# First task's operand rows picked by 0/1 matrix products, and a limit of two indirect transfers in flight in the tile loop

**Profile.** How to read it: one execution, slowest core, us unless ns; L and a number is a source line. 1 busy time by engine, 2 the same in 40 slices (tenths; PEclk the granted TensorE clock), 3 DMA queues, 4 the chain that set the end, 5 groups by cost and what they waited for, 6 DMA issues and landing times.

```text
span 427.7 us, 9436 instructions
## 1 busy us (share of the span) xinstructions
PE 402.5 (94%) x2944; PEld 235.4 (55%) x2963; DVE 318.9 (75%) x1185; ACT 268.4 (63%) x611; POOL 150.9 (35%) x244
## 2 busy tenths in 40 slices
PE   6989899999999999999999999999989999999984
PEld 3444423543534534454534444434867889999954
DVE  5769979977887888889796997445686765555646
ACT  3568466576767566775657576886655754455761
POOL 3157200081000200106648332504277575334520
PEclk9999999999999999999999999999999999999998
DMA  5145071151210400300400000592012233210136
GB/s 156 53 135 162 25 177 45 37 169 57 64 52 1 102 15 0 113 3 0 115 1 21 22 26 20 189 279 47 14 50 72 74 87 95 76 37 25 35 117 204
DMA packets 28796, 31.78 MB, mean 74 GB/s; under 512 B 4827, under 2 KB 23363, under 8 KB 28243
## 3 DMA queue, kind: packets, MB, share of 16 engines
q1 hardware_dynamic: 25959, 25.82, 21.4%
q0 software_dynamic: 2272, 4.67, 3.2%
q10 hardware_dynamic: 516, 0.69, 0.5%
HBM read 21.04 MB, written 9.85 MB: 72 GB/s over the span
## 4 chain that ended last, share of the span: by engine, by line
PE 67%; DVE 15%; DMA 6%; issue 5%; POOL 2%; ACT 2%; SPq 1%; DVEq 0%; ACTq 0%; POOLq 0%
PE oacc L1740 15%; PE sc L1716 12%; PE mx L1685 11%; PE sc L1873 6%; PE oacc L1888 6%; DVE mxp L1286 4%; DVE masked L1282 3%; PE mx L1840 2%; PE sc L1721 2%; POOL slot_rows L777 2%; PE mx L1749 2%; PE mx L1829 1%; DMA S<-negT 1%; ACT osb L950 1%; DMA S<-first_q_parts 1%
## 5 line engine op out<-in xcount | busy, mean ns | idle before, releaser
L941 ACT ACTIVATE pr<-sc 128x512 f32<-128x512 f32 (+1 forms) x295 | 156.0, 579 | 81.7 <-PE sc L1721 43.4
L1282 DVE CUSTOM_DVE_ANT_0 masked<-mx,later 128x128 f32<-128x128 f32 (+3 forms) x256 | 111.3, 485 | 13.8 <-PE mx L1685 12.9
L1685 PE MATMUL mx<-S 72*128 72x512 bf16 (+3 forms) x384 | 110.5, 328 | 7.0 <-DVE mxp L1282 2.7
L1716 PE MATMUL sc<-S 75*128 75x512 bf16 (+3 forms) x371 | 108.6, 328 | 0.8 <-DMA S<-negT 0.7
L1286 DVE TENSOR_REDUCE mxp<-mx 128x1 f32<-128x512 f32 x128 | 82.5, 684 | 20.5 <-PE mx L1685 20.1
L1740 PE MATMUL oacc<-pr,vb 128*32 128x512 f32 (+3 forms) x768 | 73.9, 493 | 0.3
L1011 ACT ACTIVATE pr<-sc,bcur 128x128 f32<-128x128 f32 x156 | 44.6, 369 | 26.7 <-PE sc L1873 26.5
L1716 PEld LDWEIGHTS sc<-S 75*128 75x128 bf16 x371 | 34.6, 97 | 46.1 <-issue 22.2
L1685 PEld LDWEIGHTS mx<-S 72*128 72x128 bf16 x384 | 33.8, 97 | 47.2 <-DVE mxp L1282 22.4
L783 POOL DMA_INDIRECT token_results<-S,xrow x39 | 39.1, 1002 | 47.8 <-DVE S L1432 44.2
L674 POOL CAST neg<-negm 128x16 bf16<-128x16 f32 x16 | 3.2, 198 | 118.9 <-DVE negm L1295 118.9
(11 more groups left out here) (294 smaller groups left out, 485.7 us busy)
## 6 DMA issues: line engine op xcount, KB each, us to landing
S<-k_parts SPq DMA_DIRECT2D x21, 192.0 KB
S<-q_parts SPq DMA_DIRECT2D x42, 96.0 KB
xrow<-slot_rows SPq DMA_DIRECT2D x39, 64.5 KB, 1.9
S<-in_we SPq DMA_DIRECT2D x1, 2048.0 KB, 9.7
S<-in_we SPq DMA_DIRECT2D x4, 512.0 KB, 10.4
parts<-token_results SPq DMA_DIRECT2D x4, 512.0 KB, 5.1
x_sb<-in_x SPq DMA_DIRECT2D x4, 256.0 KB, 4.4
out_y<-attn SPq DMA_DIRECT2D x4, 256.0 KB, 2.3
```

The source lines that it names most:

```text
L941: act.activation(pr[:, group % NBUF, h:h + n, at:at + w], src, ACT.Exp, scale=float(DK) ** -0.5).then_inc(s["exp_done"], 1)
L1282: ins = dve.tensor_tensor_reduce(masked[:, d % 2, w * m:w * m + w], unit[a][:, w * m:w * m + w], later[:, HALF - w:HALF], 1.0, LOWEST, ALU ...
L1685: ins = pe.matmul(dst[:, w * m:w * m + w], S3[0:CROSS, r3, 1, q:q + P], S3[0:CROSS, r3, 0, kk:kk + w], start=(m == 0), stop=True, skip_gro ...
L1716: ins = pe.matmul(dst[:, w * m:w * m + w], S3[0:CROSS + 3, r3, 0, kk:kk + P], S3[0:CROSS + 3, r3, 1, q:q + w], start=(m == 0), stop=True, ...
```

**Old kernel.**

| what | value |
|---|---|
| time, median of 3 runs (lowest to highest) | 433.97 us (433.31 to 434.61) |
| the profiled execution's own time | 429.5 us |
| its span | 427.7 us |
| busy: TensorE, VectorE, ScalarE, GpSimd | 402.5 (94%), 318.9 (75%), 268.4 (63%), 150.9 us (35%) |
| chain that ended last, by engine | PE 67%, DVE 15%, DMA 6%, issue 5%, POOL 2% |
| indirect sends (L777), indirect scatters (L783) | 32 of 990 ns, 39 of 1002 ns on GpSimd |

**Task.**

```
h = layernorm(x) * (1 + ca) + sa
Q, K, V = (h @ W_dq) @ W_uq, (h @ W_dkv) @ W_uk, (h @ W_dkv) @ W_uv     # 16 heads of 8
x = x + ga * (softmax(causal(Q K^T / sqrt(8))) @ V) @ W_o
h = layernorm(x) * (1 + cb) + sb
logits = relu(h @ Wr1 + br1) @ Wr2 + br2
tg, ti = top_k(softmax(logits), 2);  tg = softmax(tg / 2)
out = silu(h @ Ws1 + bs1) @ Ws2 + bs2
for e in range(8):
    out = out + sum(tg * (ti == e)) * (silu(h @ We1[e] + be1[e]) @ We2[e] + be2[e])
x = x + gb * out
```

**Patch.** For the first task, GpSimd writes six 0/1 matrices (`picks`). TensorE multiplies them with the parts that are still on the chip, so that the 72-row operands of the first half (queries and keys) come out in PSUM, and ScalarE copies them into `S3`. Stores and loads remain for the second half, whose projections are now done in the order keys, queries, and whose keys are stored and loaded after the queries. The values of the first batch (`val` 0 and 1) move from before the maxima to between them, and the 18 filler products ahead of the maxima become four. In the tile loop GpSimd waits, ahead of each send of groups 2 and 3 and each scatter, until the second last of these transfers has landed; sends of these groups signal on two semaphores in turn.

```diff
-FILL_AFTER = {9: 1, 10: 2}
+FILL_AFTER = {8: 1, 9: 2, 10: 3}
...
-BETWEEN = {(0, 6): [("xturn", 2, 0)], (0, 9): [("xturn", 3, 0)], (0, 11): [("proj", 4, 0)], (0, 14): [("proj", 5, 0)],
+BETWEEN = {(0, 3): [("val", 0, 0)], (0, 7): [("val", 1, 0)], (0, 6): [("xturn", 2, 0)], (0, 9): [("xturn", 3, 0)], (0, 11): [("proj", 4, 0)], (0, 14): [("proj", 5, 0)],
...
-        q0 = nc.dram_tensor("first_q_parts", [2, 3, DK, HQ, HALF], BF16, kind="Internal").ap()
+        q0 = nc.dram_tensor("first_q_parts", [3, DK, HQ, HALF], BF16, kind="Internal").ap()
...
         s_in = [s[f"s_in{k}"] for k in range(3)]
         rows_in = [s[f"rows_in{k}"] for k in range(XR)]
         sent = [s[f"sent{k}"] for k in range(4)]
+        sent_by = {g: (sent[g], s[f"odd_sent{g}"]) for g in (2, 3)}
         y_stored = [s[f"y_stored{k}"] for k in range(ROWS)]
         yk_in = [s[f"yk_in{k}"] for k in range(4)]
@@ -418,8 +419,11 @@
-        QK = [(b, kq, half) for b in range(B) for half in range(2) for kq in range(2)]
-        qk_bank = [bank[2], oacc[:, 0, :], oacc[:, 1, :]]
+        QK = [(0, 0, 0), (0, 1, 0), (0, 1, 1), (0, 0, 1)] + [(1, kq, half) for half in range(2) for kq in range(2)]
+        qk_bank = [bank[2], oacc[:, 0, :], mx[:, 2, :], bank[2]]
+        picks = pr[:, 0, :, :].rearrange("p h n -> p (h n)").bitcast(BF16)[:, 0:2 * 3 * HQ * CROSS].rearrange(
+            "p (s a h r) -> p s a h r", s=2, a=3, h=HQ)
+        rows_bank = [mx[:, 0:2, :], oacc[:, 0:2, :], sc[:, 0:2, :], mx[:, 0:2, :]]
         STATS = [slice(0, 4), slice(4, 8), slice(8, 16)]
         def freed(x):
...
         def low_done(n):
             return (s["lo1_ready"], 1) if n == 1 else (s["lo_ready"], max(n, 1))
-        def load_first_q(queue, c):
-            queue.wait_ge(s[f"q_out{c}"], 48)
-            queue.dma_start(S3[0:CROSS, 1, 1, QW * c:QW * c + QW],
-                            q0[c].rearrange("a d h n -> (a d) (h n)").unsqueeze(1).broadcast_to([3 * DK, 3, QW])
-                            ).then_inc(s[f"first_in{c}"], 16)
         def part_done(part, n):
...
                 sp.dma_start(S3[CROSS:CROSS + 3, r3, 0, :].rearrange("r (m n) -> r m n", n=HALF),
                              ones3.unsqueeze(1).broadcast_to([3, HQ * S // HALF, HALF])).then_inc(s["ones_out"], 16)
-            def store_first(half):
-                cols = slice(HALF * half, HALF * half + HALF)
+            def store_first():
+                cols = slice(HALF, S)
                 for part in range(3):
-                    for kq in range(2):
-                        sp.wait_ge(*part_done(part, QK.index((0, kq, half))))
-                        dst = q0[half, part] if kq else kd[0, 0, :, part, :, cols]
-                        sp.dma_start(dst, parts[0:HQ * DK, kq, part, cols]).then_inc(s[("k_out", f"q_out{half}")[kq]], 16)
+                    for kq in (1, 0):
+                        sp.wait_ge(*part_done(part, QK.index((0, kq, 1))))
+                        dst = q0[part] if kq else kd[0, 0, :, part, :, cols]
+                        sp.dma_start(dst, parts[0:HQ * DK, kq, part, cols]).then_inc(s[("k_out", "q_out")[kq]], 16)
+            def load_first():
+                sp.wait_ge(s["q_out"], 48)
+                sp.dma_start(S3[0:CROSS, 1, 1, QW:2 * QW],
+                             q0.rearrange("a d h n -> (a d) (h n)").unsqueeze(1).broadcast_to([3 * DK, 3, QW])
+                             ).then_inc(s["first_q"], 16)
+                sp.wait_ge(s["k_out"], 48)
+                load_k(0, slice(HALF, S), s["first_k"])
             def store_parts(b):
                 u0 = 0 if b else 1
...
                 sp.dma_start(S3[CROSS:CROSS + 3, r3, 1, QW * c:QW * c + QW].rearrange("r (s q) -> r s q", q=P),
                              negT[:, c, :]).then_inc(s["negrow"], 16)
-            for c in range(2):
-                store_first(c)
-                sp.wait_ge(s["k_out"], 48 * c + 48)
-                load_k(0, slice(HALF * c, HALF * c + HALF), s[f"first_in{c}"])
-                if c:
-                    load_first_q(sp, c)
+            store_first()
+            load_first()
             store_parts(0)
             neg_rows(0, 0)
             load(1)
...
                 if i == FIRST_TILE[phase]:
                     sp.wait_ge(s["list_ready"], phase + 1)
                     for g in range((0, 2, 3)[phase], phase + 2):
-                        sp.wait_ge(sent[g], 16 * 8)
+                        for sem, sends in [(sent[g], 8)] if g < 2 else [(each, 4) for each in sent_by[g]]:
+                            sp.wait_ge(sem, 16 * sends)
                     if phase == 2:
                         sp.wait_ge(s["filled"], 16 * (NE + 1))
                 if i >= XR:
...
             chained(pool.memset(ones3[:, :].bitcast(F32), ONES2))
             pool.sem_inc(s["ones_ready"], 1)
             pool.wait_ge(s["const_ready"], 5)
+            chained(pool.memset(picks[:, :, :, :, :].rearrange("p s a h r -> p (s a h r)"), 0.0))
+            unit_of = identb[0:HQ * DK, 0:HQ * DK].rearrange("p (d h) -> p h d", h=HQ)
+            for part in range(3):
+                pool.tensor_copy(picks[0:HQ * DK, 0, part, :, :].rearrange("p h (r d a) -> p h r d a", r=3, a=3)[:, :, :, :, part],
+                                 unit_of.unsqueeze(2).broadcast_to([HQ * DK, HQ, 3, DK])).then_inc(s["sel_ready"], 1)
+                pool.tensor_copy(picks[0:HQ * DK, 1, part, :, 3 * DK * part:3 * DK * part + 3 * DK].rearrange("p h (d r) -> p h d r", r=3),
+                                 unit_of.unsqueeze(3).broadcast_to([HQ * DK, HQ, DK, 3])).then_inc(s["sel_ready"], 1)
             def low(n, r):
...
             def values(t):
                 _, b, u = place_of(t)
-                if b == 0:
-                    pool.wait_ge(s["v_done"], 2)
-                else:
-                    pool.wait_ge(*freed(("val", 3, 0)))
+                pool.wait_ge(*freed(("val", 2 * b + 1, 0)))
                 if t >= 2:
                     pool.wait_ge(s["pv_done"], NG * (t - 1))
                 src = valt[:, 8 * b:8 * b + 8, HQ * DK * u:HQ * DK * u + HQ * DK]
...
                 pool.tensor_tensor(x_sb[:, tiles, :], x_sb[:, tiles, :],
                                    bg[:, b:b + 1, :].broadcast_to([P, 4, C]), ALU.add).then_inc(s["x3_ready"], 1)
+            def two_ago_landed(sem, count):
+                if len(flying) == 2:
+                    pool.wait_ge(*flying.pop(0))
+                flying.append((sem, count))
             def send(g, n, k):
+                if g >= 2:
+                    two_ago_landed(sent_by[g][k], 16 * (n + 1))
                 if n == 0 and k == 0:
                     pool.wait_ge(s["rowi_ready"], g + 1)
                     pool.wait_ge(s["h2_ready"], g + 1)
                 pool.indirect_dma_start(xd, bass.IndirectOffsetOnAxis(ap=rowi[:, g, k, n:n + 1], axis=0),
-                                        rowsk[:, g % 2, n, k, :], None).then_inc(sent[g], 16)
+                                        rowsk[:, g % 2, n, k, :], None).then_inc(sent[g] if g < 2 else sent_by[g][k], 16)
             def scatter(i):
                 pool.wait_ge(s["y_done"], i + 1)
+                two_ago_landed(y_stored[i % ROWS], 16 * (i // ROWS + 1))
                 pool.indirect_dma_start(yd, bass.IndirectOffsetOnAxis(ap=xrow[:, i % XR, C:C + 1].bitcast(I32), axis=0),
                                         yst[:, i % ROWS, :], None).then_inc(y_stored[i % ROWS], 16)
             sends = []
+            flying = []
             norms = []
             gates = []
             turned_rows = 0
...
                 act.activation(parts[:, kq, 1, b * S + 512 * half:b * S + 512 * half + 512], r1[:, n % 2, :] if n < 4 else raw[n % 4],
                                ACT.Copy).then_inc(s["mid_ready"], 1)
-            def v_out(g):
-                act.wait_ge(s["v_ready"], g + 1)
-                act.activation(
-                    valt[:, 4 * g:4 * g + 4, :], bank[g].rearrange("p (n c) -> p n c", n=4),
-                    ACT.Copy).then_inc(s["v_done"], 1)
+            def rows_out(n):
+                kq, h = n % 2, n // 2 * 2
+                act.wait_ge(s["rows_ready"], n + 1)
+                dst = (S3[0:CROSS, 1, 0, :].rearrange("r (h n) -> r h n", h=HQ)[:, h:h + 2, 0:HALF],
+                       S3[0:CROSS, 1, 1, 0:QW].rearrange("r (h n) -> r h n", h=HQ)[:, h:h + 2, :])[kq]
+                act.activation(dst, rows_bank[n][0:CROSS], ACT.Copy).then_inc(s["rows_out"], 1)
             root(0)
             h_out(0)
...
             mid(0)
             mid(1)
             h_out(1)
+            rows_out(0)
+            rows_out(1)
+            root(2)
             hi(2)
-            root(2)
             hi(3)
-            load_first_q(act, 0)
+            rows_out(2)
             mid(2)
+            rows_out(3)
             mid(3)
-            v_out(0)
-            v_out(1)
             def normalise(n):
```

(63 more changed lines are left out.)

**Forecast.** It took the first task's operand round trip through memory and the tile loop's wait for the last of eight indirect transfers as the bounds: -0.8 + 1.1 = +0.3 us, giving 434.3 us, range 431.8 to 436.6 us.

**Effect.** The edit cost 1.9% of the run time.

| | before | after |
|---|---|---|
| median of 10 runs (lowest to highest) | 432.67 us (429.57 to 434.61) | 440.37 us (437.37 to 442.31) |
| ratio, 95% interval | | 1.019 (1.0155 to 1.0226) |
| profiled execution's own time, span | 429.5, 427.7 us | 439.96, 438.2 us |
| mean granted clock of TensorE | 0.997 | 0.987 |

The change makes the kernel 1.9% slower. The forecast was 434.3 us, with a range to 436.6 us.

The account below looks back on a forecast made before the run.

Parts of the forecast that it names:

- 0.8 us of gain: Front, up to the first scores: of 1.8 us won at the first maxima, 0.8 us survives SyncE's queue.
- 1.1 us of loss: Tile loop, limit of two in flight: +0.5 us net in the third group's burst, +0.6 us in the fourth's.
- Front: First task's operands made on chip: first maxima near 22.1 us, 1.8 us sooner, of which 0.8 us survives.
- The four copies of the new operands: Front, ScalarE: four 72x1024 copies counted at 0.85 us each, partly behind the projections.
- the cost of a pair of transfers: Tile loop: two starts take 2.52 us, landing plus restart 3.03 us, shorter landings expected; +0.2 us charged per pair.
- worst case: Tile loop limit costs the full 0.5 us for each of eight steps, front gives nothing: 437.5 us; slower had chance 0.29.
- The slack step: Third group's burst ahead of tile 9: of +1.0 us from five steps, 0.5 us vanishes in slack.

**Why the prediction was wrong.**

The change has two halves. It makes the first task's operand rows on chip instead of sending them through memory, and it lets GpSimd have only two indirect transfers in flight in the tile loop. There the eight sends of a group go out in a burst, that of the third group with scatters between the sends. The prediction put 0.8 us of gain against 1.1 us of loss and forecast no visible change, 434.3 us with 436.6 us as the upper end. Measured: 440.37 us, 1.9% slower.

**The main cause** is the limit of two transfers in flight. Put alone on the kernel before, it made that 1.0173 times as long (439.8 against 431.3 us), and the rest of the change without it made it 0.9951 of before. It costs in two ways, both measured: the first tiles of two phases (tiles 9 and 17) come 3.0 and 3.4 us later in the trace, and TensorE, idle for 2.85 and 4.16 us meanwhile, then works for some microseconds at a granted clock of 0.51 and 0.59 (at or partly at 1.2 GHz), which adds 3.3 and 1.6 us. With 16 and 24 filler products in those two stalls, and the waits left as they are, the clock stayed at 1.00 and the kernel took 1.0092 of before in place of 1.019.

**Front, rightly judged and a little undersized.** The prediction said that the first maxima start 1.8 us sooner and that 0.8 us survives, because SyncE's queue is not free for the store of the negated maxima. The maxima started 2.05 us sooner and 1.37 us survived at the first score (37.31 to 35.94 us). The queue did not hold it back: the store was issued at 33.53 us, right behind the copy that makes its data (33.30 us, 0.21 us long). Nor had it done so before the change, where the copy is at 34.67 us and the store at 34.91 us, so this reason was wrong, and it was luck that some of the gain was lost all the same. The gap to 2.05 us came from elsewhere: products of the first values wait between the maxima for a copy that stands behind eight normalisations on ScalarE, and VectorE idles 1.52 us in this part in place of 0.81. The four copies of the new operands were sized too low as well (0.85 us each, 1.01 to 1.02 us measured).

**The step that failed: the cost of a pair of transfers.** With two in flight a transfer starts only when the second last before it has landed. So a pair step, from one start to the start after next, takes the landing and what GpSimd needs to go on, or the 2.52 us of its own pace if that is longer. The prediction read one landing, the last of the fourth group's burst at 2.76 us, took 0.27 us for going on, guessed that landings would get shorter with fewer in flight, and charged 0.2 us for each pair step.

In the fourth group's burst the landings already had a median of 3.2 us before the change (seven issues). With two in flight the median of its eight did fall, to 2.8 us, but single ones took 3.4, 3.7 and 4.0 us, and those set the pace. The burst grew from 8.98 to 12.06 us between first and last start, 1.0 us for each of its three pair steps in place of 0.2.

The third group's burst grew by 1.60 us (12.88 to 14.48 us), 0.3 us for each of five steps, and here the landings were not the reason. All of it lies ahead of three scatters (gaps of 2.06, 1.78 and 1.77 us in place of 1.46, 1.27 and 1.26 us). The landings that these waited for took 2.57, 2.28 and 2.31 us, but each scatter started 0.76 us after its landing and not 0.27 us. Three times 0.49 us is an estimate of 1.5 us for this. The last landing of the burst then took 3.8 us, and from its start to the load of tile 9 there were 4.99 us in place of 3.07.

With three in flight, where three starts take 3.78 us, the kernel took 0.9966 of before and both bursts ran nearly at the free pace, so it is blocking that costs and not the number of waits, but for the half microsecond told next.

**A smaller term that was missed: a met wait ahead of one that blocks.** The half microsecond ahead of those scatters has a twin. The fourth group's first send, whose landing wait comes first, ahead of the wait for its data, started 0.78 us after its row numbers were ready (340.83 to 341.61 us), and 0.28 us before the change. It is the same 0.78 us with three in flight, where the landing had long come. In both places GpSimd blocks on a wait that has another, already met, ahead of it; a send that blocks on its landing alone starts 0.27 us after it. So this is a cost of the added wait itself. It falls on the path four times: ahead of three scatters and of this send. Why it arises stays open.

**The term that was missing altogether: the clock.** The prediction took it that a late tile costs its lateness and nothing more. When a phase's first tile is late, TensorE's instructions behind it, being in order, wait as well, and it idles. The clock went from 1.00 to 0.51 behind a stall of 2.85 us, and the 7.0 us behind it ran at that rate. A stall of 1.32 us, in the run with the limit alone, was followed by 1.00, so in these traces a longer stall brought a cost that the shorter one did not have at all. It is 4.8 us of the 10.5 us by which the span grew. The prediction's worst case, 437.5 us, had half a microsecond for each of eight steps (less 0.5 us of slack, by its number) and no clock, and so lay under nine of the ten measured runs.

The slack step held. The prediction let 0.5 us vanish ahead of tile 9. The load of tile 9 was issued 1.60 + 1.92 us later relative to the third group's first send, and the tile 3.00 us later, so 0.5 us did vanish.

**Left open.** Why landings are long. In the fourth group's burst eight stores of spare rows by SyncE go to the same memory (64.5 KB each, 2.7 us before), but they were in no run taken away. They can't be the whole reason: the third group's last send landed after 3.8 us in the changed kernel and 4.3 us with the stalls filled, with no such store beside it, and after 2.6 us with the limit alone. In the first two traces a packet of 16 KB on an instruction queue (q8 in the profile) falls into the time of that send, and in the other four, where it landed after 2.3 to 2.6 us, none does. That is a coincidence that the traces show, and no run tests it as the cause.

**What to carry to other kernels.**

A limit on transfers in flight is free only if the transfers that it admits cover the landing: compare the issue interval times the limit (2 x 1.26 = 2.52 us) with all landings of that stretch, not with the last one, and add the time that the engine needs to go on (0.27 us or 0.76 us here, by what stands ahead of the wait). Here a limit of two cost 1.7%. With three the kernel was no slower than before, and 1.7 us slower by the medians than with no limit at all, which the ratios leave in the noise. When a wait reaches TensorE, price the work behind it at the lower clock as well, and if the wait can't be removed, filler products in it are worth trying.

**What was not expected of the hardware.**

- An indirect transfer of 128 rows landed after 2.2 to 2.3 us at its best, and after up to 4.5 us beside eight other row stores, whether two or more of its kind were in flight (4.5 us with no limit, 4.3 us with a limit of two). The Trainium skill, DMA: Bandwidth & Descriptors, section Latency and other measured facts, says that the round trip to memory grows with its load; the longer landings next to the stores go with that, but no run separates the two, and the landings of 3.8 and 4.3 us in the third group's burst had no stores beside them.
- Of the indirect transfers between 302 and 362 us in all six traces, 73 had neither SyncE's loads and stores nor a packet of an instruction queue in their time, and all landed after 2.2 to 2.7 us. The three that had a packet on the instruction queue q8 and none of SyncE's transfers landed after 3.8, 4.3 and 4.4 us. No run takes such a packet away, so the cause isn't shown.
- GpSimd started an indirect transfer 0.27 us after the landing that released it, and 0.76 us after it where another wait, already met, stood ahead of the one that blocked.
- The granted clock stayed at 1.00 behind stalls of 1.28, 1.32 and 1.76 us and was 0.51, 0.50 and 0.59 behind stalls of 2.85, 3.98 and 4.16 us. It also fell to 0.56 once where TensorE had been busy all the time (234 to 242 us, with three in flight).
- 24 filler products of 128x384 (4.07 us) in a stall saved the fall of the clock and were a little too many: tile 17 followed them with no idle time, 2.59 us after the issue of its load (354.65 to 357.24 us), where without them 1.85 us pass (357.12 to 358.97 us).
